# A linear-attention block on eight cores: the second phase in two stages, with new orders for TensorE, VectorE and ScalarE

**Profile.** The page is one execution under the profiler, slowest core; times in us unless marked ns, Lnnn a source line. Parts: engine busy times, 40 slices in busy tenths (PEclk is TensorE's granted clock), DMA queues, the critical chain, the costliest instruction groups (busy, mean ns, idle before and its releaser), DMA issues.

```text
span 1627.7 us, 25382 instructions; the slowest of 8 cores (1622.3 to 1627.7 us)
## 1 busy us (share of the span) xinstructions
PE 1504.9 (92%) x7936; PEld 717.3 (44%) x7936; DVE 1194.0 (73%) x2078; ACT 994.0 (61%) x1327; POOL 252.1 (15%) x360
## 2 busy tenths in 40 slices
PE   6969999999999999999997999998989999989986
PEld 2434444544445445444433444444444444444433
DVE  0368878878878788886456877777887787787775
ACT  0245656556556565565486677776667777667732
POOL 4112111111111111110001110111111111111110
PEclk9989999999999999999998999999999999999988
DMA  9983333233322333311560123333132333123212
GB/s 146 198 200 130 130 130 130 90 119 130 97 112 103 130 130 130 130 55 51 207 156 27 52 104 117 116 130 108 74 115 106 117 130 127 63 109 117 79 65 91
DMA packets 36642, 185.16 MB, mean 114 GB/s; under 512 B 3488, under 2 KB 5536, under 8 KB 28320
## 3 DMA queue, kind: packets, MB, share of 16 engines
q1 hardware_dynamic: 27744, 168.88, 28.8%
q0 software_dynamic: 8768, 14.68, 6.3%
HBM read 114.34 MB, written 83.89 MB: 122 GB/s over the span
## 4 chain that ended last, share of the span: by engine, by line
PE 68%; ACT 15%; DVE 7%; issue 5%; DMA 2%; DVEq 1%; POOL 1%; ACTq 0%; POOLq 0%
PE pp L288 36%; PE pp L309 14%; PE pp L281 12%; PE psT L294 5%; ACT rr L558 4%; ACT er L550 3%; ACT rr L551 3%; DMA W<-A 2%; DVE tr L763 2%; ACT tr L587 2%; ACT rr L564 1%; DVE tr L782 1%; PE pp L263 1%; DVE vb L751 1%; ACT L587 1%
## 5 line engine op out<-in xcount | busy, mean ns | idle before, releaser
L288 PE MATMUL pp<-u2f,W 128*128 128x512 bf16 x3072 | 697.0, 381 | 11.5 <-DVE tr L763 6.5
L288 PEld LDWEIGHTS pp<-u2f,W 128*128 128x128 bf16 x3072 | 295.0, 98 | 341.3 <-issue 19.9
L281 PE MATMUL pp<-W,vb 128*128 128x512 bf16 x1024 | 243.3, 393 | 15.4 <-DVE tr L782 13.9
L309 PE MATMUL pp<-Mb,uf 128*128 128x512 bf16 x1024 | 234.2, 383 | 6.8 <-ACT uf L482 6.8
L281 PE MATMUL pp<-Mb,uf 128*128 128x512 bf16 x1024 | 232.6, 381 | 7.7 <-DVE tr L763 7.7
L495 ACT ACTIVATE tr<-tr 128x1024 f32<-128x1024 f32 x64 | 67.6, 1057 | 275.8 <-DVE tr L649 275.7
L294 PE MATMUL psT<-ibf,u 128*128 128x128 bf16 x1536 | 119.4, 222 | 56.0 <-DVE uf L758 44.8
L281 PEld LDWEIGHTS pp<-W,vb 128*128 128x128 bf16 x1024 | 101.8, 101 | 145.3 <-issue 38.6
L281 PEld LDWEIGHTS pp<-Mb,uf 128*128 128x128 bf16 x1024 | 100.1, 98 | 131.1 <-issue 13.1
L309 PEld LDWEIGHTS pp<-Mb,uf 128*128 128x128 bf16 x1024 | 100.8, 99 | 129.1 <-issue 11.3
L294 PEld LDWEIGHTS psT<-ibf,u 128*128 128x128 bf16 x1536 | 102.3, 99 | 103.9 <-issue 64.7
(11 more groups left out here) (64 smaller groups left out, 1738.7 us busy)
## 6 DMA issues: line engine op xcount, KB each, us to landing
xr<-x SPq DMA_DIRECT2D x16, 2048.0 KB, 12.3
y1sp<-xr SPq DMA_DIRECT2D x16, 2048.0 KB, 6.9
xr<-y1sp SPq DMA_DIRECT2D x16, 2048.0 KB, 10.0
out<-xr SPq DMA_DIRECT2D x64, 512.0 KB, 2.7
u2sp<-u2f SPq DMA_DIRECT2D x16, 1024.0 KB, 5.1
u2f<-u2sp SPq DMA_DIRECT2D x16, 1024.0 KB, 12.1
W<-A POOLq DMA_DIRECT2D x16, 256.0 KB, 23.1
W<-Wt POOLq DMA_DIRECT2D x16, 128.0 KB, 19.6
```

The lines of the kernel that those rows point to most:

```text
L281: ins = t.matmul(out=pair[:, 512 * h: 512 * h + 512], lhsT=lhs[:, lcols(c): lcols(c) + 128], rhs=rhs[:, D * c + 512 * h: D * c + 512 * h + ...
L288: ins = t.matmul(out=bank, lhsT=w[:, D * d + 128 * c: D * d + 128 * c + 128], rhs=fm[:, TILE * d: TILE * d + TILE], start=(d == 0), stop=( ...
L309: ins = t.matmul(out=F1PAIR(b)[:, 512 * h: 512 * h + 512], lhsT=UF[b % 4][:, 128 * c: 128 * c + 128], rhs=Mb[:, D * c + 512 * h: D * c + 5 ...
```

**Starting point.**

| | before |
|---|---|
| median of three runs | 1626.93 us (1626.13 to 1628.49) |
| the profiled execution's own time | 1629.25 us |
| its span on the slowest core (of 8: 1622.3 to 1627.7) | 1627.7 us |
| TensorE matmuls busy | 1504.9 us (92%) |
| VectorE busy | 1194.0 us (73%) |
| ScalarE busy | 994.0 us (61%) |
| GpSimd busy | 252.1 us (15%) |
| mean granted TensorE clock, by core | 0.976 to 0.980 |
| chain that ended last | TensorE 68%, ScalarE 15%, VectorE 7% |

**Task.**

```python
# x: (32, 2048, 1024) float32, all weights 1024 x 1024; ffn_* are three weights in a row
def ffn(x):  return tanh(x @ weight @ aux_weight1 @ aux_weight2 + bias)
def attn(x):
    Q = elu(x @ Wq + bq) + 1
    K = elu(x @ Wk + bk) + 1
    KV = sum over rows of K * (x @ Wv + bv);  Ksum = sum over rows of K     # per sequence
    V = Q * KV / (Q * Ksum + 1e-6)
    return gelu(V @ Wo + bo)

x = x + 0.5 * ffn(layernorm(x))
x = x + attn(layernorm(x))
x = x + 0.5 * ffn(layernorm(x))
```

**Modification.** In the second phase the query chunks of a tile now go with the transposes and the feed-forward blocks of the tile before it, and its own output blocks follow at once, so that a tile's attention lies in one turn of the loop and its feed-forward in the next. TensorE's order in a turn is q0 q1 q2, transpose 0, q3 q4 q5, transpose 1, f0, q6, transpose 2, q7, f1, transpose 3, f2, f3, o0 o1 o2 o3. The banks are given out anew; the first output block waits for V chunk by chunk instead of for all eight; ScalarE's and VectorE's orders are written out to go with it. The results of the feed-forward get four buffers of their own (Tf) in the room of Wv, which the second phase doesn't use, and all four Tr hold attention outputs. The normalisation norm3 stays an instruction of ScalarE, at other places of its order. Lines taken away are left out of the diff where the kernel above shows them.

```diff
@@ -65,6 +65,8 @@
     nb = [sb(f"nb{i}", 1) for i in range(4)]
     c_mhalf, c_eps6 = sb("c_mhalf", 1), sb("c_eps6", 1)
+    Tf = [W2.bitcast(F32)[:, D * i: D * i + D] for i in range(4)]
+
     PP = [nc.alloc_psum_tensor(f"pp{i}", [128, D], F32).ap() for i in range(3)]
     psT = [nc.alloc_psum_tensor(f"psT{i}", [128, D], BF16).ap() for i in range(2)]
     PB = [PP[i // 2][:, 512 * (i % 2): 512 * (i % 2) + 512] for i in range(6)] + [p.bitcast(F32) for p in psT]
@@ -101,10 +103,13 @@
     def yslot(k):
         return (k + 1) % 3
-    QBANK = [PP[0][:, 0:512], PP[0][:, 512:1024], PP[1][:, 0:512], PP[1][:, 512:1024],
-             PP[2][:, 0:512], PP[2][:, 512:1024], PP[0][:, 0:512], PP[0][:, 512:1024]]
-    OPAIR = [PP[1], PP[0], PP[2], PP[1]]
-    FPAIR = [PP[2], PP[1], PP[0], PP[2]]
+    HB = [PP[i // 2][:, 512 * (i % 2): 512 * (i % 2) + 512] for i in range(6)]
+    QHALF = (4, 3, 5, 4, 0, 1, 3, 2)
+    OPAIR = [PP[2], PP[0], PP[1], PP[0]]
+    FPAIR = [PP[2], PP[0], PP[2], PP[0]]
+
+    def qbank(k, c):
+        return HB[c % 6] if k == 0 else HB[QHALF[c]]
     def U1BUF(b):
         return U[b] if b < 4 else U[b % 2]
@@ -376,35 +381,33 @@
         t.wait_ge(s_wq, 16)
...
         def q_chunk(k, c):
             if c == 0:
                 t.wait_ge(s_u2ld[k % 2], 16 * (k // 2 + 1))
...
+            if k >= 1:
+                if c in (0, 2):
+                    t.wait_ge(v_bo, 4 * (k - 1) + 1)
+                elif c == 1:
+                    t.wait_ge(v_bo, 4 * (k - 1) + 3)
+                elif c == 3:
+                    t.wait_ge(a_q, 8 * k + 1)
+                elif c in (4, 5):
+                    t.wait_ge(v_bo, 4 * k)
+                elif c == 6:
+                    t.wait_ge(a_q, 8 * k + 2)
+            elif c < 2:
+                t.wait_ge(v_b1, NB)
+            elif c == 2:
+                t.wait_ge(a_kr, 8 * NT - 1)
+            elif c == 3:
+                t.wait_ge(v_kv, 8 * NT - 1)
+            elif c == 4:
+                t.wait_ge(a_kr, 8 * NT)
+            elif c == 5:
+                t.wait_ge(v_kv, 8 * NT)
+            else:
+                t.wait_ge(a_q, c - 5)
+            chunk_matmul(qbank(k, c), W3, c, U2F[k % 2]).then_inc(p_q, 1)
         def u3_transpose(b):
             t.wait_ge(a_n3, b + 1)
@@ -414,59 +417,77 @@
         def o_block(k, q):
             if q == 0:
...
                 if k == 0:
                     t.wait_ge(s_wo, 16)
+                    t.wait_ge(a_q, 6)
+                else:
+                    t.wait_ge(v_bf, 4 * (k - 1) + 3)
+            elif q == 1:
+                if k == 0:
+                    t.wait_ge(a_q, 8)
+                else:
+                    t.wait_ge(v_bf, 4 * k)
+            elif q == 2:
+                t.wait_ge(a_q, 8 * (k + 1))
+            else:
+                t.wait_ge(v_bo, 4 * k + 2)
+            for h in range(2):
+                for c in range(NCH):
+                    if q == 0 and h == 0:
+                        t.wait_ge(v_V, 8 * k + c + 1)
+                    ins = t.matmul(out=OPAIR[q][:, 512 * h: 512 * h + 512],
+                                   lhsT=Vb[k % 2][:, TILE * c + 128 * q: TILE * c + 128 * q + 128],
+                                   rhs=W1[:, D * c + 512 * h: D * c + 512 * h + 512],
+                                   start=(c == 0), stop=(c == NCH - 1))
+            ins.then_inc(p_o, 1)
+
+        def ffn2(k, q):
+            b = 4 * k + q
+            if q == 0:
                 if k + 1 < NT:
                     t.wait_ge(a_q, 8 * (k + 1) + 4)
                 else:
...
+                    t.wait_ge(v_bo, 4 * k + 1)
             elif q == 1:
                 if k + 1 < NT:
...
+                    t.wait_ge(a_q, 8 * (k + 1) + 6)
                 else:
...
+                    t.wait_ge(v_bo, 4 * k + 4)
             else:
...
+                t.wait_ge(v_bf, b - 1)
             t.wait_ge(v_t3, b + 1)
             block_matmul(FPAIR[q], UF[b % 4], lambda c: 128 * c, Mb).then_inc(p_f2, 1)
...
+        for k in range(NT):
+            q_chunk(k, 0)
+            q_chunk(k, 1)
+            q_chunk(k, 2)
+            if k >= 1:
+                u3_transpose(4 * (k - 1) + 0)
+            q_chunk(k, 3)
+            q_chunk(k, 4)
+            q_chunk(k, 5)
+            if k >= 1:
+                u3_transpose(4 * (k - 1) + 1)
+                ffn2(k - 1, 0)
+            q_chunk(k, 6)
+            if k >= 1:
+                u3_transpose(4 * (k - 1) + 2)
+            q_chunk(k, 7)
+            if k >= 1:
+                ffn2(k - 1, 1)
+                u3_transpose(4 * (k - 1) + 3)
+                ffn2(k - 1, 2)
+                ffn2(k - 1, 3)
+            o_block(k, 0)
+            o_block(k, 1)
+            o_block(k, 2)
+            o_block(k, 3)
+        u3_transpose(NB - 4)
+        for q in range(1, 4):
+            u3_transpose(NB - 4 + q)
+            ffn2(NT - 1, q - 1)
+        ffn2(NT - 1, 3)
     def scalar_program(a):
         for h in range(2):
@@ -547,8 +568,8 @@
                 a.wait_ge(v_V, n - 3)
             else:
                 a.wait_ge(v_kv, 8 * NT)
-            a.activation(out=ER[n % 4], in_=QBANK[c], func=AF.Exp, bias=bcol["bq"][:, c:c + 1], scale=1.0)
-            a.activation(out=RR[n % 4], in_=QBANK[c], func=AF.Relu, bias=bcol["bq"][:, c:c + 1],
+            a.activation(out=ER[n % 4], in_=qbank(k, c), func=AF.Exp, bias=bcol["bq"][:, c:c + 1], scale=1.0)
+            a.activation(out=RR[n % 4], in_=qbank(k, c), func=AF.Relu, bias=bcol["bq"][:, c:c + 1],
                          scale=1.0).then_inc(a_q, 1)
         def den_ln(k, c):
@@ -570,40 +591,62 @@
             a.activation(out=U[b % 4], in_=XR[yslot(b // 4)][:, D * (b % 4): D * (b % 4) + D], func=AF.Identity,
                          bias=rs[2][b % 4][:, 2:3], scale=rs[2][b % 4][:, 1:2]).then_inc(a_n3, 1)
...
         def gelu(k, q):
             b = 4 * k + q
             a.wait_ge(v_bo, b + 1)
...
+            a.activation(out=Tr[b % 4], in_=Tr[b % 4], func=AF.Gelu_apprx_tanh).then_inc(a_g, 1)
         def tanh2(k, q):
             b = 4 * k + q
             a.wait_ge(v_bf, b + 1)
...
+            a.activation(out=Tf[q], in_=Tf[q], func=AF.Tanh).then_inc(a_th2, 1)
+
+        for k in range(NT):
+            q_out(k, 0)
+            q_out(k, 1)
+            q_out(k, 2)
+            den_ln(k, 0)
+            if k >= 1:
+                norm3(4 * (k - 1) + 1)
+            q_out(k, 3)
+            den_inv(k, 0)
+            if k >= 1:
+                norm3(4 * (k - 1) + 2)
+            den_ln(k, 1)
+            q_out(k, 4)
+            den_ln(k, 2)
+            den_inv(k, 1)
+            den_inv(k, 2)
+            den_ln(k, 3)
+            q_out(k, 5)
+            den_inv(k, 3)
+            if k >= 1:
+                norm3(4 * (k - 1) + 3)
+            den_ln(k, 4)
+            q_out(k, 6)
+            den_inv(k, 4)
+            den_ln(k, 5)
+            q_out(k, 7)
+            den_inv(k, 5)
+            den_ln(k, 6)
+            den_ln(k, 7)
+            den_inv(k, 6)
+            den_inv(k, 7)
+            if k >= 1:
+                tanh2(k - 1, 0)
+                tanh2(k - 1, 1)
+            gelu(k, 0)
+            gelu(k, 1)
+            if k >= 1:
+                tanh2(k - 1, 2)
+                tanh2(k - 1, 3)
+            gelu(k, 2)
+            norm3(4 * k + 0)
+            gelu(k, 3)
+        for q in range(1, 4):
+            norm3(4 * (NT - 1) + q)
+        for q in range(4):
+            tanh2(NT - 1, q)
     def vector_program(v):
         v.memset(c_mhalf, -0.5)
@@ -760,14 +803,14 @@
         def bias_o(k, q):
             b = 4 * k + q
             v.wait_ge(p_o, b + 1)
-            v.tensor_tensor(out=Tr[2 * (b % 2)], in0=OPAIR[q], in1=BO, op=ALU.add).then_inc(v_bo, 1)
+            v.tensor_tensor(out=Tr[b % 4], in0=OPAIR[q], in1=BO, op=ALU.add).then_inc(v_bo, 1)
         def resid2(k, q):
             b = 4 * k + q
             if q == 0:
                 v.wait_ge(s_y1ld[yslot(k)], 16 * (k // 3 + 1))
             v.wait_ge(a_g, b + 1)
-            v.tensor_tensor(out=yrows(b), in0=yrows(b), in1=Tr[2 * (b % 2)], op=ALU.add).then_inc(v_y2, 1)
+            v.tensor_tensor(out=yrows(b), in0=yrows(b), in1=Tr[b % 4], op=ALU.add).then_inc(v_y2, 1)
         def stats3(b):
             if b >= 4:
@@ -779,43 +822,82 @@
         def bias_f(k, q):
             b = 4 * k + q
             v.wait_ge(p_f2, b + 1)
...
+            v.tensor_tensor(out=Tf[q], in0=FPAIR[q], in1=BF, op=ALU.add).then_inc(v_bf, 1)
         def resid3(b):
             v.wait_ge(a_th2, b + 1)
             v.wait_ge(a_n3, b + 1)
...
+            v.scalar_tensor_tensor(out=yrows(b), in0=Tf[b % 4], scalar=0.5, in1=yrows(b),
                                    op0=ALU.mult, op1=ALU.add).then_inc(v_out, 1)
...
+        for k in range(NT):
+            q_feature(k, 0)
+            if k >= 1:
+                stats3(4 * (k - 1) + 2)
+                u3_out(4 * (k - 1) + 0)
+            q_feature(k, 1)
+            if k >= 1:
```

(82 more changed lines are left out.)

**Outcome.** The edit saved 5.1% of the run time.

The kernel after takes 1544.97 us (median of four executions, 1543.27 to 1545.93); the kernel before, timed beside it, takes 1627.53 us. The ratio is 0.9492, with a 95% interval of 0.9476 to 0.9509. In some executions of this study, of the kernel before too, the cores of one die had a lower clock; those are left out, and numbers of cores are from dies that were not disturbed.

The account below looks back on a forecast made before the run. TensorE was taken to bound the second phase, at 43.9 us a tile once it runs through. 822 to the first query result + 34 for tile 0 + 659 for 15 tiles + 30 tail = 1545; predicted 1546 us, 1534 to 1574.

Parts of the forecast that it names:

- The floor of a tile: Second phase, TensorE: 192 matmuls at 41.9 us and four transposes at 1.8 make about 43.5 us a tile.
- That the new orders mesh: Second-phase tile: banks, psT buffers and last V chunk ready 0.3 to 0.6 us before TensorE; 43.9 us allows failed slacks.
- The sum: Whole kernel: 822 to first query result, 34 for tile 0, 659 for 15 tiles, 30 for the tail; 1545 us.
- The first tile: Tile 0 of the second phase, nothing between: some 34 us, 20 through ScalarE and 14 of output blocks.
- a first query result: Start of the second phase: the first query result was taken to be there at 822 us.
- The tail: End of the kernel: one feed-forward of four blocks, 30 us by estimate.
- the loss: Second phase before: 4.7 us a tile of TensorE idle, at transposes and blocks, plus busy time slow after pauses, clock 0.96.
- The strongest case against: Output blocks: ScalarE-VectorE chain not covered by three feed-forward blocks, TensorE waits 9.5 us, tile 53, 1681 us; slower 0.04.

**Why the prediction was right.**

Forecast were 1546 us (1534 to 1574) and faster; measured were 1544.97, and the way there was mostly the one forecast: TensorE running through a tile. What had held the tile up before was read wrongly.

**The main cause.** In the kernel before, a tile of the second phase was a query stage of 23.80 us, in which ScalarE was busy 21.52 and VectorE 16.10, and behind it a block stage of 24.59 us, in which VectorE was busy 21.55 and ScalarE 13.46. Their sum, 48.39 us, was the tile, over a TensorE floor of 43.27. The change puts the block work of one tile among the query work of the next in VectorE's order, so that neither engine paces a stage of its own any more, and TensorE runs through: 43.27 us a tile, all of it busy. Fifteen tiles by 5.12 us are 77 of the 86 us by which the profiled spans differ; by subtraction the other 9 lie in the head and the tail, and no run took them apart. Shown by: with one of ScalarE's query operations (the inverse of the denominator) left out of the kernel before, the query stage alone fell (to 20.58) and the kernel took 1575.5 us; with a part of VectorE's third layer-norm statistics left out, the block stage alone fell (to 22.82) and it took 1602.16; with VectorE's old grouping put back into the kernel after, the tile rose to 57.51 and the kernel to 1750.43. The first two show what set the tile before; the last shows that the gain needs VectorE's new order, but not what that order is worth alone, since 57.51 us is more than the 48.39 of before: ScalarE's new order, which stayed, waits for VectorE's.

The Trainium skill says on the page "Perfetto Trace Analysis", section "Optimization Strategy", that a kernel can have several regimes with a different most-contended engine in each, and that interleaving them can help. The trace agrees: 21.52 of 23.80 us on ScalarE, 21.55 of 24.59 us on VectorE, and 5.12 us a tile from interleaving them.

**The floor of a tile: right.** The prediction worked it out as 43.5 us, from 192 matmuls (41.9) and four transposes (1.8); these two add up to 43.7, and the floor measured is 43.27. The Trainium skill, page "TensorE: Matmul & The Clock Gate", section "Back-to-back issue gap", gives columns/2.4 + 2.5 ns between isolated matmuls at the full clock, which is 215.8 ns for 512 columns, and about 131 ns in a stream of weight loads and matmuls. This kernel is such a stream, and its trace has 13.81/64 = 215.8 ns: it bears out the first figure and not the second, and the trace decides.

**That the new orders mesh: right, and better than was allowed for.** Going through a tile by hand gave slacks of 0.3 to 0.6 us at the banks, the psT buffers and the last V chunk, and the prediction added 0.4 us a tile for slacks that fail. Next to none did: from 880 to 1500 us TensorE waited 0.2 us in all. The slack at V was bought by the wait chunk by chunk: with a wait for all eight chunks the tile took 44.29 us and the kernel 1561.42.

**The sum: right in total, with terms that are off both ways.** The tile was put at 43.9 and is 43.27 (15 x 0.63 = 9.4 too much). The first tile was put at 34 us behind a first query result at 822, so its end at 856; TensorE came to the next tile at 857.4. The query result is there at 818.5 already, but the first output block starts 22.7 us behind it instead of 20, and its 64 output matmuls, slow at first behind a wait of 11.27 us, took 16.40 us instead of 14; TensorE then waits 1.27 us for ScalarE in tile 1. The tail was put at 30 us and took 33.5, with 7.4 us in which TensorE waits for the third layer norm. The median time then stands 3.3 us over the profiled span, 1.6 of it in the profiled execution itself. These cancel to within 1 us, which is luck; each is well inside the range.

**What was read wrongly.** The prediction put the loss down to TensorE's waits and in part to the clock (0.96 in a tile). They were symptoms. In the kernel before, a tile at the full clock (TensorE busy 43.71 us) and a tile with slow matmuls (busy 45.22 us, clock 0.96) both last 48.39 us. With VectorE's copy of the second transpose, which frees the buffer of the fourth, moved earlier in the kernel before, the idle time at the transposes fell from 42.4 to 13.4 us and the clock in the query stage rose from 0.93 to 1.00; the waits came back at the blocks (from 19.3 to 54.9 us), and the kernel took 1628.49 us against 1628.65. Nor was it buffers: with the new buffers alone the kernel took 1628.52. The forecast held all the same, because it summed the floor of the new order and did not subtract the waits of the old one.

**The strongest case against: did not come about.** A tile of 53 us, from a V chain that three feed-forward blocks don't cover, was priced at 1681 us. The chain is covered, and only just: in the tile from 1204.97 us on the last V chunk is done at 1235.54 us, and its matmul, the eighth of the first output block, starts at 1234.64 + 7 x 0.216 = 1236.15, 0.6 us later.

What stays open: the new banks and ScalarE's new order were not undone by themselves, so their shares are not known. That TensorE's new order is needed as well is argued from the kernel before, whose bank waits follow its own order; neither the kernel after with TensorE's old order nor the kernel before with TensorE's new one alone was tried.

**What to carry to other kernels.**

When no engine is full over a whole loop turn, cut the turn where an engine changes its kind of work (here ScalarE's table loads) and look at each part: two parts that are each nearly full on a different engine add up, and a wait taken away on a third engine only moves. The remedy is to mix the two parts in the order of the engine that is idle in one of them, and it pays only if all the orders fit together: one engine's order put back alone cost more than the whole change had gained. To forecast it, go through a turn of the new order with the measured durations, check each buffer's slack, and sum the floor of the engine that stays full; once that engine runs through, a pause of it counts in full (here 0.9 us of waiting made the tile 1.02 us longer).

**What was not expected of the hardware.**

A gain in TensorE's clock can be worth nothing. With VectorE's copy of the second transpose moved earlier in the kernel before, the mean granted clock rose from 0.976-0.980 to 0.984-0.988 over the cores, and the time stayed (1628.49 us against 1628.65). With VectorE's old grouping in the kernel after, waits of 3.9 to 5.2 us were followed by slow matmuls (32 in 9.77 us instead of 7.07) and the clock granted over that tile was 0.91; there, where TensorE's stream lay on the path, the slow matmuls cost 4.2 us a tile on top of the waits.
